# Scores of four pairs in one run over eight buffers, joined value tables, smaller loads late in the second half, and a position term moved to TensorE

### What does this kernel compute?

```python
def conv(x, Wq, bq, Wk, bk, Wv, bv, gK, bK, gV, bV, g_ln, b_ln):      # x is _gn(x): 32 groups
    xs = transpose(x, (0, 2, 3, 1)).reshape(b, n, c)                  # n = 128 * 128 pixels, c = 256
    q = proj(xs + pos, Wq, bq)                                        # 8 heads of d_k = 32
    k = _ln(proj(xs + pos, Wk, bk), gK, bK)                           # layer norm over each head
    v = _ln(proj(xs, Wv, bv), gV, bV)
    scores = einsum('bhnd,bhne->bhde', k, v) / n                      # one 32 x 32 matrix a head
    out = einsum('bhnd,bhde->bhne', q, scores)
    out = out + out
    return _ln(out over all 256 channels, g_ln, b_ln), back in (b, c, h, w)

return x + conv(_gn(x), ...)
```

### What was edited?

- The scores of four pairs are made in one run, in the middle of every fourth pair's projection (five to eight pairs behind it), and there are eight `kv` buffers where there were six. The last eight pairs, where it was six, are scored behind the last projection.
- The value table of a pair is joined: the vectors of both rows lie side by side in a buffer, and each partition gets them as one piece of 496 numbers where it got two of 248. There are four such buffers where there were three. The keys' part lies ahead of them, and VectorE's addition reads the table in another order of dimensions.
- Of the loads of the second channel half, two of four groups are cut into four of two groups. The statistics of its first 24 groups, where it was 26, are aggregated ahead of the rest.
- In the last group of the second stage, TensorE adds the position term for its last two rows (a float32 matmul of the identity with the term), and VectorE and ScalarE read those rows from PSUM, without VectorE's addition.
- The store of the last two rows is cut by channel half, and each part waits for its own half.
- The buffers into which the first groups are loaded again follow the new counts, and the scratch space of software DMA is set to 4096 bytes.

```diff
@@ -52,8 +52,8 @@
 EPS = 1e-5
-KVR = 6
-TABR = 3
+KVR = 8
+TABR = 4
 VROW = 2 * C
@@ -62,13 +62,13 @@
 POOL_EARLY = (3, 7, 11)
-FIRST_PART = (28, 26)
+FIRST_PART = (28, 24)
 WARM = range(18, 32, 2)
...
-    sizes = [[4] * 7 + [2, 1, 1], [4] * 5 + [2] * 5 + [1, 1]]
+    sizes = [[4] * 7 + [2, 1, 1], [4] * 3 + [2] * 9 + [1, 1]]
     return [(c, sum(sizes[c][:i]), size) for c in range(CH) for i, size in enumerate(sizes[c])]
@@ -77,6 +77,9 @@
 NRE = 7
+BATCH = 4
+TAB_HOMES = tuple(range(PAIRS - TABR, PAIRS))
+KV_HOMES = tuple(p for p in range(PAIRS - KVR, PAIRS) if p % KVR >= 2)[:NRE - TABR]
@@ -107,7 +110,7 @@
-        kvtab = [sb(f"kvtab{i}", [P, 2, 2 * C]) for i in range(TABR)]
+        kvtab = [sb(f"kvtab{i}", [P, 2 * 2 * C]) for i in range(TABR)]
         kadd = sb("kadd", [P, KN])
@@ -153,7 +156,7 @@
         wc = flat(kv[1])[:, 0:CH * KV].rearrange("p (c d) -> p c d", c=CH)
-        setup = flat(kvtab[1])[:, 0:NSETUP]
+        setup = kvtab[1][:, 0:NSETUP]
         lmat = sq[1][:, 0:256].rearrange("p (j d) -> p j d", j=CH)
@@ -170,8 +173,8 @@
         wout = [flat(t)[:, 0:CH * GPIX].rearrange("p (c t) -> p c t", c=CH) for t in kv[0:2]]
-        first_again = [flat(t).rearrange("p (c t) -> p c t", c=CH)
-                       for t in (kvtab[1], kvtab[2], kvtab[0], kv[4], kv[5], kv[2], kv[3])]
+        first_again = [t.rearrange("p (c t) -> p c t", c=CH)
+                       for t in [kvtab[p % TABR][:] for p in TAB_HOMES] + [flat(kv[p % KVR]) for p in KV_HOMES]]
         parts = xr[:].bitcast(F16).rearrange("p c g (s t) -> p c g s t", s=2)
@@ -208,6 +211,18 @@
             return a.rearrange("p t (h d) -> p t h d", d=NR)
+
+        def in_psum(g, t):
+
+            return g == GROUPS - 1 and t >= GTILES // 2
+
+        def halves_of(a):
+
+            return a.rearrange("p t (a h) d -> p t a h d", a=2)
+
+        def table(p):
+
+            return kvtab[p % TABR][:, 0:4 * KN].rearrange("p (a t h d) -> p t a h d", a=2, t=2, d=NR)
@@ -344,7 +359,7 @@
         x_group = x.rearrange("b (c p) (k r) w -> k p (b c) (r w)", p=P, k=GROUPS)
-        vrow_pair = vrow_dram.rearrange("(k r) c -> k r c", r=2)
+        vrow_pair = vrow_dram.rearrange("(k r) c -> k (r c)", r=2)
@@ -375,16 +390,16 @@
                     sp.wait_ge(kv_evac, p - TABR + 1)
-                sp.dma_start(kvtab[p % TABR][:, :, KN:KV], vrow_pair[p].unsqueeze(0).broadcast_to([P, 2, KN])
+                sp.dma_start(kvtab[p % TABR][:, 2 * KN:4 * KN], vrow_pair[p].unsqueeze(0).broadcast_to([P, 2 * KN])
                              ).then_inc(tab_loaded[p % TABR], 16)
...
                     if g < TABR:
-                        sp.wait_ge(kv_evac, PAIRS - TABR + g + 1)
+                        sp.wait_ge(kv_evac, TAB_HOMES[g] + 1)
                     else:
-                        sp.wait_ge(scored, (59, 60, 63, 64)[g - TABR])
+                        sp.wait_ge(scored, KV_HOMES[g - TABR] + 1)
                 else:
@@ -417,13 +432,15 @@
             store_half(last - 2, 1)
-            for b in range(2):
-                px = slice(b * GPIX // 2, (b + 1) * GPIX // 2)
-                sp.wait_ge(last_ready, CH + CH * (b + 1))
-                sp.dma_start(y_group[last][:, :, px], x_again(last)[:, :, px]).then_inc(last_stored, 16)
+            half = GPIX // 2
+            sp.wait_ge(last_ready, 2 * CH)
+            sp.dma_start(y_group[last][:, :, 0:half], x_again(last)[:, :, 0:half]).then_inc(last_stored, 16)
+            for c in range(CH):
+                sp.wait_ge(last_ready, 2 * CH + c + 1)
+                sp.dma_start(y_group[last][:, c, half:GPIX], x_again(last)[:, c, half:GPIX]).then_inc(last_stored, 16)
             sp.wait_ge(stored[0], (GROUPS // 2 - 1) * 16)
             sp.wait_ge(stored[1], (GROUPS // 2 - 2) * 16)
-            sp.wait_ge(last_stored, (2 * CH + 2) * 16)
+            sp.wait_ge(last_stored, (3 * CH + 1) * 16)
@@ -527,8 +544,7 @@
                     dve.wait_ge(scored, p - KVR + 1)
-                dve.tensor_tensor(kept_places(kv[q][:]), heads(kv_ps[p % KVPS]),
-                                  heads(kvtab[p % TABR][:, :, 0:KV]), ALU.add).then_inc(kv_evac, 1)
+                dve.tensor_tensor(halves_of(kept_places(kv[q][:])), halves_of(heads(kv_ps[p % KVPS])), table(p), ALU.add).then_inc(kv_evac, 1)
@@ -537,8 +553,8 @@
                     dve.wait_ge(scored, p - KVR + 1)
-                dve.tensor_tensor(kept_places(kv[q][:, t:t + 1, :]), heads(kv_ps[p % KVPS][:, t:t + 1, :]),
-                                  heads(kvtab[p % TABR][:, t:t + 1, 0:KV]), ALU.add).then_inc(done, 1)
+                dve.tensor_tensor(halves_of(kept_places(kv[q][:, t:t + 1, :]))[:, 0], halves_of(heads(kv_ps[p % KVPS][:, t:t + 1, :]))[:, 0],
+                                  table(p)[:, t], ALU.add).then_inc(done, 1)
@@ -644,16 +660,19 @@
-                def add(b):
-                    two = slice(2 * b, 2 * b + 2)
-                    dve.wait_ge(o_ready, 2 * g + b + 1)
+                def add():
+                    two = slice(0, 2)
+                    dve.wait_ge(o_ready, 2 * g + 1)
                     dve.tensor_tensor(z[i][:, two, :], o_ps[i][:, two, :], otab.unsqueeze(1).broadcast_to([P, 2, C]),
...
                 def variance(b):
-                    dve.wait_ge(o_added, 2 * g + b + 1)
+                    if b == 0:
+                        dve.wait_ge(o_added, 2 * g + 1)
+                    else:
+                        dve.wait_ge(o_ready, 2 * g + 2)
                     for t in (2 * b, 2 * b + 1):
-                        ins = dve.bn_stats(obn[:, i, t, :], z[i][:, t, :])
+                        ins = dve.bn_stats(obn[:, i, t, :], z[i][:, t, :] if b == 0 else o_ps[i][:, t, :])
                     ins.then_inc(last_obn, 1)
@@ -666,9 +685,8 @@
-                add(0)
+                add()
                 variance(0)
-                add(1)
                 inverse_half(0)
@@ -765,7 +783,7 @@
             for t in kvtab:
-                ins = act.copy(t[:, :, 0:KN], kadd[:].unsqueeze(1).broadcast_to([P, 2, KN]))
+                ins = act.copy(t[:, 0:2 * KN].rearrange("p (t d) -> p t d", t=2), kadd[:].unsqueeze(1).broadcast_to([P, 2, KN]))
             ins.then_inc(kadd_filled, 1)
@@ -903,7 +921,8 @@
                     for t in (2 * b, 2 * b + 1):
-                        ins = act.activation(z[i][:, t, :], z[i][:, t, :], ACT.Copy, scale=orstd[:, i, t:t + 1])
+                        ins = act.activation(z[i][:, t, :], z[i][:, t, :] if b == 0 else o_ps[i][:, t, :], ACT.Copy,
+                                             scale=orstd[:, i, t:t + 1])
                     ins.then_inc(z_last, 1)
@@ -1147,9 +1166,9 @@
                         mm.then_inc(tile_proj, 1)
-                    if t == 0 and p >= KVR and p % 2 == 0:
-                        scores(p - KVR)
-                        scores(p - KVR + 1)
+                    if t == 0 and p >= KVR and p % BATCH == 0:
+                        for older in range(p - KVR, p - KVR + BATCH):
+                            scores(older)
                 mm.then_inc(kv_proj, 1)
@@ -1195,7 +1214,10 @@
                         pe.matmul(out, hi(c, g)[:, px], m_lo[:, c, :], start=False, stop=False)
-                        mm = pe.matmul(out, lo(c, g)[:, px], m_hi[:, c, :], start=False, stop=c == CH - 1)
+                        mm = pe.matmul(out, lo(c, g)[:, px], m_hi[:, c, :], start=False,
+                                       stop=c == CH - 1 and not in_psum(g, t))
+                    if in_psum(g, t):
+                        mm = pe.matmul(out, ident, otab, start=False, stop=True)
                     if t % 2 == 1:
@@ -1345,7 +1367,8 @@
-    nc = bacc.Bacc("TRN2", target_bir_lowering=False, num_devices=CORES)
+    nc = bacc.Bacc("TRN2", target_bir_lowering=False, num_devices=CORES,
+                   dynamic_dma_scratch_size=4096)
     args = [nc.dram_tensor("x_dram", (1,) + x.shape[1:], F32, kind="ExternalInput").ap()]
```

### Where does the old version spend its time?

The page is one execution under the profiler, slowest core; times in us unless marked ns, Lnnn a source line. Parts: engine busy times, 40 slices in busy tenths (PEclk is TensorE's granted clock), DMA queues, the critical chain, the costliest instruction groups (busy, mean ns, idle before and its releaser), DMA issues.

```text
span 376.8 us, 10010 instructions; the slowest of 8 cores (374.0 to 376.8 us)
## 1 busy us (share of the span) xinstructions
PE 331.3 (88%) x3960; PEld 215.1 (57%) x3960; DVE 313.1 (83%) x706; ACT 293.0 (78%) x586; POOL 243.7 (65%) x269
## 2 busy tenths in 40 slices
PE   1602369999999999999999999979999999999993
PEld 2601122454545545545455454548999999999982
DVE  0789888999898888988989889966889889888885
ACT  1034896999998989989899767433899999999994
POOL 1534487488777877878688765620367666766794
PEclk9955587999999999999999999999999999999999
DMA  7999995343444444444444444586499999999646
GB/s 220 317 330 340 334 313 158 77 107 90 97 86 90 88 92 93 85 88 95 88 90 86 93 95 83 119 210 211 136 269 277 278 318 302 318 280 308 231 169 224
DMA packets 38814, 68.61 MB, mean 182 GB/s; under 512 B 2512, under 2 KB 19408, under 8 KB 37232
## 3 DMA queue, kind: packets, MB, share of 16 engines
q1 hardware_dynamic: 38720, 67.85, 65.6%
q0 software_dynamic: 48, 0.13, 0.1%
HBM read 51.06 MB, written 16.90 MB: 180 GB/s over the span
## 4 chain that ended last, share of the span: by engine, by line
PE 51%; ACT 24%; DMA 14%; DVE 5%; issue 4%; POOL 0%; SPq 0%; DVEq 0%; ACTq 0%; POOLq 0%
PE ps L1132 15%; PE ps L1136 14%; PE ps L1133 14%; DMA x_image<-x_dram 14%; ACT sq L893 11%; ACT kv L916 11%; PE ps L1164 6%; ACT ostd L890 2%; DVE orstd L640 2%; PE ps L1117 1%; DVE stats L438 1%; PE ps L1267 1%; DVE obn L632 1%; DVE sq L627 1%; ACT sq L906 0%
## 5 line engine op out<-in xcount | busy, mean ns | idle before, releaser
L1132 PE MATMUL ps<-wkv_hi,x_image 128*128 128x496 f16 x256 | 96.4, 376 | 6.4 <-POOL x_image L1001 6.1
L1133 PE MATMUL ps<-wkv_lo,x_image 128*128 128x496 f16 x256 | 95.9, 375 | 0.0
L1136 PE MATMUL ps<-wkv_hi,x_image 128*128 128x496 f16 x256 | 95.9, 374 | 0.0
L530 DVE TENSOR_TENSOR kv<-ps,kvtab 128x992 f32<-128x992 f32 x63 | 74.8, 1189 | 21.4 <-PE ps L1136 21.0
L824 ACT ACTIVATE sq<-kv 128x992 f32<-128x992 f32 x63 | 65.0, 1032 | 22.3 <-DVE kv L530 20.9
L552 DVE TENSOR_REDUCE ssum<-sq 128x32 f32<-128x992 f32 x63 | 71.1, 1131 | 0.0
L1017 POOL TENSOR_TENSOR kv<-kv,factor 128x512 f32<-128x512 f32 x63 | 66.0, 1047 | 4.9
L1197 PE MATMUL ps<-sq,x_image 128*128 128x256 f16 x252 | 68.7, 273 | 0.0
L1198 PE MATMUL ps<-sq,x_image 128*128 128x256 f16 x252 | 68.7, 273 | 0.0
L1196 PE MATMUL ps<-sq,x_image 128*128 128x256 f16 x252 | 68.7, 273 | 0.0
L1023 POOL TENSOR_TENSOR x_image<-x_image,kv 128x1024 f32<-128x1024 f32 x22 | 51.8, 2356 | 21.9 <-ACT kv L916 21.5
(11 more groups left out here) (156 smaller groups left out, 476.3 us busy)
## 6 DMA issues: line engine op xcount, KB each, us to landing
x_image<-x_dram SPq DMA_DIRECT2D x31, 512.0 KB, 7.8
kvtab<-vrow_dram SPq DMA_DIRECT2D x64, 248.0 KB, 4.7
x_image<-x_dram SPq DMA_DIRECT2D x12, 1024.0 KB, 19.1
y_dram<-x_image SPq DMA_DIRECT2D x22, 512.0 KB, 6.0
kv<-x_dram SPq DMA_DIRECT2D x4, 512.0 KB, 8.4
y_dram<-kv SPq DMA_DIRECT2D x4, 512.0 KB, 7.5
kvtab<-x_dram SPq DMA_DIRECT2D x3, 512.0 KB, 4.3
y_dram<-kvtab SPq DMA_DIRECT2D x3, 512.0 KB, 5.0
```

Of the source, the lines that this page charges most:

```text
L530: dve.tensor_tensor(kept_places(kv[q][:]), heads(kv_ps[p % KVPS]), heads(kvtab[p % TABR][:, :, 0:KV]), ALU.add).then_inc(kv_evac, 1)
L1132: pe.matmul(out, hi(c, g)[:, px], wkv_hi[:, c, :], start=c == 0, stop=False)
L1133: pe.matmul(out, hi(c, g)[:, px], wkv_lo[:, c, :], start=False, stop=False)
L1136: return pe.matmul(out, lo(c, g)[:, px], wkv_hi[:, c, :], start=False, stop=c == CH - 1)
```

### How fast was the old version?

| What | Value |
|---|---|
| Time, median of 3 runs | 379.19 us (379.17 to 379.88) |
| The profiled execution's own time | 378.9 us |
| Span of its slowest core | 376.8 us |
| Spans of the eight cores | 374.0 to 376.8 us |
| Mean granted TensorE clock of the cores | 0.946 to 0.958 |
| Busy: TensorE (PE), VectorE (DVE) | 331.3 us (88%), 313.1 us (83%) |
| Busy: ScalarE (ACT), GpSimd (POOL) | 293.0 us (78%), 243.7 us (65%) |
| Three projection matmuls L1132, L1133, L1136 on the chain that ended last | 15%, 14%, 14% |
| Image load on that chain | 14% |
| ScalarE L893 and L916 (second stage) on that chain | 11%, 11% |
| Busy from 101.3 to 159.5 us (58.2 us): PE, DVE, ACT, POOL | 58.2, 49.9, 52.6, 45.6 us |
| Busy from 260 to 360 us: PE, DVE, ACT, POOL | 99.8, 88.1, 90.3, 63.2 us |

### What happened to the run time?

Run time went down by 0.52%.

The changed kernel took 377.09 us in the median against 379.18 us for the kernel before in the same sessions; the ratio is 0.9948, with a 95% interval of 0.9926 to 0.9971. The profiled execution took 376.66 us, with core spans of 372.0 to 374.5 us (before: 374.0 to 376.8 us).

The account below looks back on a forecast made before the run. The prediction took TensorE to set the first stage's pace, with VectorE the limit over the last pairs. Gains of 1.8 + 0.2 + 0.3 = 2.3 us led to 376.9 us, range 375.2 to 378.8 us.

Parts of the forecast that it names:

- two pairs' scores: End of the first stage: scores of two more pairs, 0.65 us, move behind the last projection, where TensorE waits anyway.
- The price of a switch: First stage, TensorE: each switch to scores and back costs about 0.16 us; 15 fewer save 2.4 us.
- VectorE as the limit of the last pairs: End of first stage: VectorE's 2.67 us a pair exceeds TensorE's 2.5 us; its last addition comes 1.8 us earlier, not 3.
- The load: Image load, limited by DMA: smaller loads and an earlier aggregation give about 0.3 us at most, 0.2 us in the sum.
- The end: End of the kernel, ScalarE the chain: storing the first half beside the other half's work gains 0.3 us.
- The way to a slower kernel: First stage: new table order lengthens VectorE's addition by 0.3 us, giving about 382 us; chance of slower 0.06.

### Why was the prediction right, and which of its terms were not?

The time was forecast at 376.9 us and measured at 377.09 us, 0.52% below the kernel before (0.29% to 0.74%). The main cause of the gain is what the forecast named: TensorE goes half as often from projections to scores and back in the first stage, and two pairs' scores move behind the last projection. Between the second half's shift and the last projection the mean over the cores fell from 181.6 to 178.5 us, 3.0 us. With the runs set back to two pairs and all else kept, that stretch was 2.1 us longer on the same chip (180.5 against 178.4 us). With two pairs scored ahead of the last projection again, it was 1.2 us longer in the mean (179.6 against 178.4 us), and 0.8 us between two cores that lost nothing in waits. Together these are 2.9 to 3.3 us, so the two parts account for the 3.0 us.

That the sum came out right is partly luck, as several terms were off and their errors cancel. By the means of the two profiles, the last scores came 2.9 us earlier within the first stage (3.0 less 0.15 us), where the forecast had 1.8 us; the start lost 0.4 us where it was to gain 0.2 us; the second stage with its end lost 0.3 us where it was to gain 0.3 us.

- **The price of a switch was too low, and a cost was missing.** The forecast took 0.16 us a switch and 15 switches, 2.4 us, and 0.65 us for the two pairs' scores. Two periods of 5.82 us became one of 11.43 us, which is 0.21 us. On the least disturbed cores the runs of two cost 3.0 us more (180.2 against 177.2 us), 14 x 0.21. Up to 2.1 us of that are lost again on single cores (up to 3.4 us in a second profile, 0.7 and 1.2 us in the mean of the eight), mostly in waits inside the long runs of 128 loads, which end on no semaphore of another engine (0.98 us at 95.79 us on the slowest core; 1.24 us on the worst core of a second profile). On no core of the kernel before is there such a wait ahead of the last projection, and on none with runs of two pairs. On the least disturbed cores the gain is thus larger than forecast, and in the mean it is the forecast's 3.0 us.
- **VectorE as the limit of the last pairs: right in kind, half the size.** The forecast let VectorE lose 1.2 us against TensorE over the last pairs, from 2.67 us a pair. VectorE's last addition starts 1.0 us behind the last projection where it was 0.5 us, so 0.5 to 0.6 us are lost. The term was mis-sized, in part because durations in the rows overlap. In the changed kernel's timeline VectorE's additions start 2.52 us apart when it doesn't wait, although the three operations between add up to 2.67 us:

```profile
235.63 1.19 DVE L547 TENSOR_TENSOR kv<-ps,kvtab 128x992 f32<-128x992 f32 x1 [1.40 <-PE ps L1155]
236.74 0.34 DVE L574 RECIPROCAL rstd<-kv 128x32 f32<-128x32 f32 x1
237.00 1.13 DVE L568 TENSOR_REDUCE ssum<-sq 128x32 f32<-128x992 f32 x1
238.15 1.19 DVE L547 TENSOR_TENSOR kv<-ps,kvtab 128x992 f32<-128x992 f32 x1
```

  At 2.52 us against 2.5 us a pair by itself would cost nothing. The loss shows over the whole end: from the start of that first addition VectorE works 8.2 us without a stop to its last addition (243.8 us), while TensorE needs only 7.1 us to its last projection (242.75 us). In the kernel before the same stretch holds one more run of scores, and TensorE needs 7.9 us.
- **That it limits at all was shown.** With the two pairs back ahead of the last projection, the last projection came 0.80 us later, VectorE's last addition only 0.17 us, and the last two pairs' scores 0.24 us.
- **The load: no gain.** The forecast gave 0.2 us to smaller loads and an earlier aggregation. The second half's shift came 0.4 us later (63.7 to 64.1 us), and on one other chip 0.3 us later than in a kernel with the old loads; on another there was no difference. No profile shows a gain; the old loads were not put back by themselves.
- **The end: no gain.** The forecast gave it 0.3 us. Two float32 matmuls add 0.4 us to TensorE, which is at least as full as ScalarE in this stage (99.8 against 90.3 us busy of 100 us before): the chain that ended last ran over ScalarE there before (24% of the span) and runs over TensorE after (ScalarE 1%). The earlier statistics and the store in two parts give 0.36 us back. With the old end alone put back both numbers return: 113.5 us instead of 113.9 us on undisturbed cores, and 10.4 instead of 10.1 us in the mean.
- **The way to a slower kernel did not come.** The forecast feared that the table's new order of dimensions makes VectorE's addition 0.3 us longer. It takes 1192 ns, as before.

What the forecast did not see at all is how much hangs on one more wait. While the first stage ends, the image's second load begins to fill the DMA queues. TensorE then stops 21 matmul records before the end of the scores, for 0.2 to 1.2 us on six of eight cores of the kernel before. In the changed kernel it was 0.4 us on one core and at most 0.15 us on the others in one profile, and 0.3 to 3.2 us, on all eight, in a profile on another chip. With the scores in runs of two pairs over eight buffers it was 1.4 to 5.2 us on all eight, and that kernel was 1.0% slower than the kernel before. With the second load held back until the first matmuls of the second stage were done, the wait vanished, and the same kernel took 378.6 instead of 384.8 us. So load and wait are tied together by an experiment.

The traces also show what TensorE waits for: its own program. The profile counts 31 packets of 0.51 MB in all in a queue of instructions, 16 KB each. On the core with the wait of 5.2 us, one of them starts at 253.9 us, 3 us into the wait, and TensorE goes on at 256.1 us. The same holds everywhere. In all eleven profiles, over all their cores, TensorE stood 91 times for 0.3 us or more inside a run of scores, and at only five places of the program, its matmul records 471, 1362, 2253, 2762 and 2890. Each of these waits ends 1.2 to 1.6 us after such a packet has landed, although the packets come 8.5 us apart in the mean (3 to 15 us). Where TensorE passes these places without such a wait, the packet before it had mostly landed much earlier (4.5 us in the median). And the places lie 891, 891, 509 and 128 records apart, which is 7, 7, 4 and 1 times 127.3 or nearly so, while 31 packets for 3964 records are one for every 128. The Trainium skill, Runtime: NRT & Kernel Launch, under "Instruction fetch mechanics", says that an engine's instructions are refilled by its own DMA queue in blocks of 16 KiB, which agrees with the size of these packets. It also calls the cost of crossing a block mostly hidden; that holds for most of the 31 packets here, but not at these places, where TensorE stood for up to 5.2 us. Why the kernel with runs of two pairs waits longer there than that with runs of four is open.

What stays open is why the runs of four alone, with three tables in pieces of 248 numbers and the old loads and end, gained nothing in the time (382.3 us, where the kernel before had 381.1 and the whole change 379.3 us), although their first stage was as short as that of the whole change and their mean span was 1.3 us below that of the kernel before. The slowest core was 4.4 us above the mean of the eight, against 2.1 us in the changed kernel. The joined tables halve the packets of the stage (16,332 to 8,926 between 70 and 240 us in the two profiles), so they may leave more room for instruction packets. On the slowest core of the runs of four alone, two waits of 2.2 and 2.5 us (records 471 and 2890) end 1.4 and 1.3 us after such a packet. But the joined tables were not put back by themselves, so that they make the difference is only argued. Nor was the whole change run with the second load held back.

### What carries over to other kernels?

Price a merged or split run by the distance from one start to the next, not by adding up durations: rows of pipelined instructions overlap, and here three VectorE operations of 2.67 us came every 2.52 us. Long runs of very short matmuls use up the program quickly: 128 records of scores go by in 1.24 us here, and as many of projections in 27 us. Where "issue" waits stand inside them, look at what the DMA queues carry at that moment, and try to start a bulk transfer a little later. And since a kernel on eight cores ends with its slowest, compare the mean of the cores and their spread apart: an edit can shorten a stage and the mean of the cores, and still gain nothing.

### What was not expected of the hardware?

**A wait of TensorE can be paid twice.** Where TensorE stood for some time at the end of the first stage, its granted clock could fall from 1.0 to 0.5 (1.2 GHz) for 3.4 to 6.8 us behind it, and the eight float32 matmul records of the mixing that follow took 2.09 us instead of 1.16 us. This happened on all 8 cores with runs of two pairs, and on none once the second load was held back and the wait was gone. In the changed kernel's first profile it happened on cores 4 and 5, which then lie 1.5 us or more behind the others. There the wait alone does not decide: ahead of it, cores 0 and 5 both stood 0.84 us before the last two pairs' scores, and the clock fell on core 5 alone. The changed kernel, first core 4 and then core 0:

```profile
250.43 2.09 PE L1289 MATMUL ps<-sq,wql 128*128 128x129 f32 x8 [0.16 <-DVE sq L619]
```

```profile
249.46 1.16 PE L1289 MATMUL ps<-sq,wql 128*128 128x129 f32 x8 [0.16 <-DVE sq L619]
```

**One chip granted a third level.** On the first of the two chips of the experiments the recorded clock in the first stage was 0.81 in stretches of some 7 to 25 us, with 1.0 between them, while TensorE was busy all the time. The matmuls then came 0.255 us apart instead of 0.209 us. Runs of four alone, core 4, by stretches (PE first, PEclk third from the end):

```profile
76.00:91.00 15.00, 15.00 (x183) 7.03 (x182) 12.49 (x16) 13.92 (x28) 13.08 (x17) 0.81 0.32 92
91.00:106.00 15.00, 15.00 (x195) 7.49 (x193) 13.39 (x16) 13.16 (x27) 10.57 (x14) 1.00 0.38 89
```

The kernel before took 16 us more there than on the other chip. If the time at 0.81 is counted as lost by its missing 0.19, the stretch lost 20 to 25 us on the cores with runs of four alone, and 17 to 21 us on six of the eight cores with runs of two (2.8 us on the other two). That is one profile each, and the changed kernel itself was not run on that chip, so that the denser first stage is the reason is not shown.
